# Attention's values and probabilities turned by transposing DMAs in a fused recurrent, attention and expert layer

## The diff under test

The value blocks of a tile are turned by four transposing DMAs once the projection is done (`vtrans`), into `vT`, in every tile. From t = 1 on the probabilities of each step are turned by a transposing DMA from `pb` to `pT`, which SyncE issues after the normalisation; at t = 0 TensorE still turns them. The buffers of probabilities go from three to four. From t = 1 on the second product of step j is done at the end of step j + 1, and that of step 15 inside the out-projection, which waits for the attention output by blocks of 128 tokens. The evictions of the second product move by one step on VectorE and ScalarE.

```diff
-    pb = [F2[:, i * 512:(i + 1) * 512] for i in range(3)]
-    ptv = [F2[:, 1536 + i * 768:1536 + (i + 1) * 768] for i in range(2)]
+    pb = [F2[:, i * 512:(i + 1) * 512] for i in range(4)]
+    pT = [F2[:, 2048 + i * 512:2048 + (i + 1) * 512] for i in range(4)]
+    vT = R3[:, 2048:4096].bitcast(BF16)
...
+        def vtrans(t):
+            sync.wait_ge(a_vv, t * 8 + 8)
+            sync.wait_ge(v_vd, t * 8 + 8)
+            for b in range(4):
+                sync.dma_start(out=vT[:, b * 1024:(b + 1) * 1024].rearrange("p (k n) -> p k n", n=128),
+                               in_=vt[:, b * 1024:(b + 1) * 1024], transpose=True).then_inc(s_vT[b], 16)
...
         load_x(2)
+        vtrans(0)
         for i in range(NE):
             load_e(i)
...
             load_m(m0 + 14)
-            ec(t, A_S0 + A_ATT + A_WO)
+            vtrans(t)
+            ec(t, 2 + A_S0)
+            for j in range(16):
+                sync.wait_ge(g_pn, t * 16 + j + 1)
+                sync.dma_start(out=pT[j % 4].rearrange("p (k n) -> p k n", n=128),
+                               in_=pb[j % 4], transpose=True).then_inc(s_pT[j % 4], 16)
+                ec(t, 2)
+            ec(t, A_WO)
...
+        def pv(t, j):
+            if j % 4 == 0:
+                pe.wait_ge(s_vT[j // 4], 16 * (t + 1))
+            if t == 0:
+                pe.wait_ge(v_ptv, j + 1)
+            else:
+                pe.wait_ge(s_pT[j % 4], 16 * (4 * (t - 1) + j // 4 + 1))
+            if j >= 2:
+                pe.wait_ge(v_o, t * 16 + j - 1)
+                pe.wait_ge(a_o, t * 16 + j - 1)
+            bo = bk[4 + j % 2]
+            for g in range(4):
+                mm = pe.matmul(bo[:, g * 128:(g + 1) * 128],
+                               vT[:, (2 * j + g // 2) * 128:(2 * j + g // 2 + 1) * 128],
+                               pT[j % 4][:, g * 128:(g + 1) * 128], start=True, stop=True)
+            mm.then_inc(p_o, 1)
...
         def att(t):
...
             for j in range(16):
                 if j + 2 < 16:
                     score(t, j + 2)
-                if t >= 1:
-                    ec(t, 1)
...
-                for p in range(2):
-                    pe.transpose(bb[:, 512 + p * 128:512 + (p + 1) * 128],
-                                 vt[:, (2 * j + p) * 128:(2 * j + p + 1) * 128], idb[:, :])
-                for g in range(4):
-                    mm = pe.transpose(bb[:, g * 128:(g + 1) * 128],
-                                      pb[j % 3][:, g * 128:(g + 1) * 128], idb[:, :])
...
+                ec(t, 2)
+                if j >= 1:
+                    pv(t, j - 1)
...
         def wo(t):
...
-                if u == 0:
-                    pe.wait_ge(v_o, t * 16 + 16)
-                    pe.wait_ge(a_o, t * 16 + 16)
+                if t >= 1 and u == 2:
+                    pv(t, 15)
+                    pe.wait_ge(a_p, t * 16 + 16)
...
+                if t >= 1 and half == 0:
+                    pe.wait_ge(v_o, t * 16 + 4 * tb + 4)
+                    pe.wait_ge(a_o, t * 16 + 4 * tb + 4)
...
-                if j >= 3:
-                    s.wait_ge(p_ptv, t * 16 + j - 2)
+                if j >= 4 and t == 0:
+                    s.wait_ge(p_ptv, j - 3)
+                elif j >= 4:
+                    s.wait_ge(s_pT[j % 4], 16 * (4 * (t - 1) + j // 4))
```

More of the change, by code:

```diff
@@ L151, in build_program @@
     s_t1, s_t2, s_wd, g_wd = sem("s_t1"), sem("s_t2"), sem("s_wd"), sem("g_wd")
+    s_vT = [sem(f"s_vT{i}") for i in range(4)]
+    s_pT = [sem(f"s_pT{i}") for i in range(4)]
     def opair(j, hl, r):
@@ L323, in pnorm @@
             gp.tensor_tensor(
-                pb[j % 3][:, :].rearrange("p (g n) -> p g n", n=128),
-                pb[j % 3][:, :].rearrange("p (g n) -> p g n", n=128),
+                pb[j % 4][:, :].rearrange("p (g n) -> p g n", n=128),
+                pb[j % 4][:, :].rearrange("p (g n) -> p g n", n=128),
                 sml[:, RS + (j % 2) * 4:RS + (j % 2) * 4 + 4].rearrange("p (g o) -> p g o", o=1)
@@ L579, in score, with att_first @@
             mm.then_inc(p_s, 1)
+        def pv(t, j):
[14 more added lines that the diff above has]
+            mm.then_inc(p_o, 1)
+        def att_first():
+            score(0, 0)
+            score(0, 1)
+            for j in range(16):
+                if j + 2 < 16:
+                    score(0, j + 2)
+                if j >= 2:
+                    pe.wait_ge(v_ptv, j - 1)
+                pe.wait_ge(g_pn, j + 1)
+                bb = bkb[2 + j % 2]
+                for g in range(4):
+                    mm = pe.transpose(bb[:, g * 128:(g + 1) * 128],
+                                      pb[j % 4][:, g * 128:(g + 1) * 128], idb[:, :])
+                mm.then_inc(p_ptv, 1)
+                if j < 8:
+                    wout(1, j)
+                pv(0, j)
         def att(t):
-            if t >= 1:
-                ec(t, A_S0 - 2)
+            ec(t, A_S0 - 2)
             score(t, 0)
-            if t >= 1:
-                ec(t, 1)
+            ec(t, 1)
             score(t, 1)
-            if t >= 1:
-                ec(t, 1)
+            ec(t, 1)
             for j in range(16):
@@ L629, in wo @@
                 tb, half = u // 2, u % 2
-                if u == 0:
-                    pe.wait_ge(v_o, t * 16 + 16)
-                    pe.wait_ge(a_o, t * 16 + 16)
+                if t >= 1 and u == 2:
+                    pv(t, 15)
+                    pe.wait_ge(a_p, t * 16 + 16)
+                if t == 0 and u == 0:
+                    pe.wait_ge(v_o, 16)
+                    pe.wait_ge(a_o, 16)
+                if t >= 1 and half == 0:
+                    pe.wait_ge(v_o, t * 16 + 4 * tb + 4)
+                    pe.wait_ge(a_o, t * 16 + 4 * tb + 4)
                 if t == 0 and u in (2, 3):
@@ L675, in pe_prog @@
         wq(0)
-        att(0)
+        att_first()
         t2(1, range(4))
@@ L831, in att @@
                 s.wait_ge(v_mx, t * 16 + j + 1)
-                if j >= 3:
-                    s.wait_ge(p_ptv, t * 16 + j - 2)
+                if j >= 4 and t == 0:
+                    s.wait_ge(p_ptv, j - 3)
+                elif j >= 4:
+                    s.wait_ge(s_pT[j % 4], 16 * (4 * (t - 1) + j // 4))
                 for g in range(4):
-                    r = s.activation(out=pb[j % 3][:, g * 128:(g + 1) * 128],
+                    r = s.activation(out=pb[j % 4][:, g * 128:(g + 1) * 128],
                                      in_=bk[j % 2][:, g * 128:(g + 1) * 128], func=AF.Exp,
@@ L839, in att @@
                 r.then_inc(a_p, 1)
-                if j >= 2:
-                    oev(t, j - 2)
+                if j >= 2 and t == 0 or j >= 3:
+                    oev(t, j - (2 if t == 0 else 3))
                 if t == 0:
@@ L851, in att @@
                         ln1_app(t + 1, j - 11)
-            oev(t, 14)
-            oev(t, 15)
+            for j in range(14 if t == 0 else 13, 16):
+                oev(t, j)
         def ln3_first():
@@ L1097, in att @@
                     oev(t, j - 1)
[L1098 to L1101, removed]
                 if t == 0:
+                    v.wait_ge(p_ptv, j + 1)
+                    if j >= 4:
+                        v.wait_ge(p_o, j - 3)
+                    v.tensor_copy(pT[j % 4], bkb[2 + j % 2][:, 0:512]).then_inc(v_ptv, 1)
                     if j == 8:
@@ L1114, in att @@
                 ec(t, 1)
-                if t >= 1:
-                    oev(t, j)
+                if t >= 1 and j >= 1:
+                    oev(t, j - 1)
             if t == 0:
@@ L1123, in wo @@
                 sl = slice(u * 512, (u + 1) * 512)
+                if t >= 1 and u == 2:
+                    oev(t, 15)
                 v.wait_ge(p_wo, t * 8 + u + 1)
```

## What the kernel has to compute

```python
x = x + recurrent(layernorm(x))            # W_in, alpha, beta, v, scan over tokens, W_out
y = layernorm(x)
h = rmsnorm(y)
q = (h @ Wq + bq).reshape(b, t, 16, 64)
k, v = split(((h @ Wdown + bdown) @ Wup + bup).reshape(b, t, 16, 128))
att = softmax(einsum('bthd,btgd->bthg', q, k) / 8)
out = einsum('bthg,btgd->bthd', att, v).reshape(b, t, 1024)
y = y + (out @ Wo + bo)
h2 = rmsnorm(y)
gate = softmax(h2 @ Wg + bg)               # 8 experts
x = x + y + einsum('btd,edf,bte->btf', h2, We, gate)
```

## Baseline

| what | before |
|---|---|
| time, median of three runs | 1953.08 us |
| the profiled execution's own time (its span on the slowest core) | 1950.4 us |
| TensorE matmul busy | 1847.7 us (95%) |
| VectorE / ScalarE / GpSimd busy | 1276.7 / 813.6 / 220.7 us |
| line 603, value transposes on TensorE | 256 |
| line 606, probability transposes on TensorE | 512 |
| expert weight load, 1 MB, issue to landing (median) | 5.8 us |
| DMA hardware queue, share of 16 engines | 45.0% |

### Profiler output for the unedited kernel

The page is one execution under the profiler, slowest core; times in us unless marked ns, Lnnn a source line. Parts: engine busy times, 40 slices in busy tenths (PEclk is TensorE's granted clock), DMA queues, the critical chain, the costliest instruction groups (busy, mean ns, idle before and its releaser), DMA issues.

```text
span 1950.4 us, 31199 instructions; the slowest of 8 cores (1940.5 to 1950.6 us)
## 1 busy us (share of the span) xinstructions
PE 1847.7 (95%) x10105; PEld 894.7 (46%) x10304; DVE 1276.7 (65%) x2229; ACT 813.6 (42%) x2233; POOL 220.7 (11%) x213
## 2 busy tenths in 40 slices
PE   4998569999999999999999999999999999999999
PEld 2443334544445544454444544454444544445444
DVE  2758658863678646886468746786467864587644
ACT  3446455521355343553435434444335534263200
POOL 4631211200002000120001100020000200011000
PEclk9999868999999999999999999999999999999999
DMA  8996974766363565436544384544745364633443
GB/s 277 342 334 132 131 136 120 189 168 237 130 186 118 155 233 166 137 131 193 196 151 152 109 259 151 158 146 123 246 166 151 117 191 158 170 109 130 143 153 136
DMA packets 98250, 332.97 MB, mean 171 GB/s; under 512 B 56480, under 2 KB 56480, under 8 KB 65056
## 3 DMA queue, kind: packets, MB, share of 16 engines
q1 hardware_dynamic: 92864, 284.04, 45.0%
q0 software_dynamic: 5232, 46.94, 10.7%
HBM read 303.97 MB, written 48.23 MB: 181 GB/s over the span
## 4 chain that ended last, share of the span: by engine, by line
PE 86%; DVE 4%; issue 4%; ACT 2%; DMA 2%; SPq 1%; DVEq 1%; POOL 1%; ACTq 0%; POOLq 0%
PE bank L395 42%; PE bank L454 15%; PE bank L436 5%; PE bank L540 5%; PE bank L638 5%; PE bank L486 5%; PE bank L619 2%; PE bank L576 2%; PE bank L606 1%; SPq L269 1%; PE bank L561 1%; PE bank L603 1%; DVE F L983 1%; PE bank L653 1%; DMA xs<-wall 1%
## 5 line engine op out<-in xcount | busy, mean ns | idle before, releaser
L395 PE MATMUL bank<-we,h2T 128*128 128x512 bf16 x3974 | 922.8, 379 | 9.6 <-DVE gat L1177 1.7
L950 DVE SCALAR_TENSOR_TENSOR xs<-bank,gat,xs 128x512 f32<-128x512 f32 x512 | 384.0, 750 | 351.6 <-PE bank L395 350.8
L395 PEld LDWEIGHTS bank<-we,h2T 128*128 128x128 bf16 x4096 | 387.0, 98 | 427.2 <-issue 11.1
L323 POOL TENSOR_TENSOR F<-F,sml 128x512 bf16<-128x512 bf16 x128 | 132.9, 1039 | 1415.4 <-DVE sml L1072 1415.4
L454 PE MATMUL bank<-F,wm 128*128 128x512 bf16 x1253 | 277.7, 380 | 4.2 <-ACT R L753 2.7
L835 ACT ACTIVATE F<-bank,sml 128x128 bf16<-128x128 f32 x512 | 181.2, 367 | 99.2 <-DVE sml L1064 98.2
L454 PEld LDWEIGHTS bank<-F,wm 128*128 128x128 bf16 x1280 | 125.4, 98 | 154.9 <-issue 5.3
L753 ACT ACTIVATE R<-bank,cpfs 128x512 f32<-128x512 f32 x64 | 43.9, 686 | 156.2 <-DVE F L983 122.5
L826 ACT ACTIVATE F<-bank 64x128 bf16<-64x128 f32 x224 | 61.2, 273 | 111.7 <-PE bank L619 109.5
L991 DVE SCALAR_TENSOR_TENSOR R<-R 128x512 f32<-128x512 f32 x64 | 48.0, 749 | 89.9 <-ACT R L759 89.9
L1045 DVE TENSOR_SCALAR kt<-bank,cphs 64x512 bf16<-64x512 f32 x128 | 89.6, 738 | 25.5 <-PE bank L561 23.1
(11 more groups left out here) (131 smaller groups left out, 1878.4 us busy)
## 6 DMA issues: line engine op xcount, KB each, us to landing
we<-wscr SPq DMA_DIRECT2D x128, 1024.0 KB, 5.8
wm<-wscr SPq DMA_DIRECT2D x84, 1024.0 KB, 5.4
wscr<-wall POOLq DMA_DIRECT2D x16, 1024.0 KB, 13.6
out<-xs SPq DMA_DIRECT2D x32, 512.0 KB, 7.8
xs<-wall POOLq DMA_DIRECT2D x14, 1024.0 KB, 9.8
xs<-x SPq DMA_DIRECT2D x7, 2048.0 KB, 8.7
we<-wall POOLq DMA_DIRECT2D x14, 1024.0 KB, 10.3
wscr<-wm SPq DMA_DIRECT2D x6, 1024.0 KB, 19.3
```

Source lines behind the costliest of these rows:

```text
L323: gp.tensor_tensor(pb[j % 3][:, :].rearrange("p (g n) -> p g n", n=128), pb[j % 3][:, :].rearrange("p (g n) -> p g n", n=128), sml[:, RS + ...
L395: mm = pe.matmul(b[:, :], hT[:, kc * 512 + tb * 128:kc * 512 + (tb + 1) * 128], we[ui % NE][:, kc * 512:(kc + 1) * 512], start=(kc == 0), ...
L950: v.scalar_tensor_tensor(dst, bk[6 + k % 2][:, :], gat[(t - 1) % 2][:, tb * 8 + e:tb * 8 + e + 1], dst, OP.mult, OP.add).then_inc(v_ec, 1)
```

## Forecast, written ahead of the run

From tile two on, attention was taken to be set by TensorE's chain of waits. The terms 38 + 10 + 2 - 10 - 8 - 3 = 29 us saved led from 1953.1 to 1924 us, range 1903 to 1953.

## On the chip

The edit cost 3.3% of the run time.

The change made the kernel slower. The median of four runs was 2024.62 us (2007.12, 2023.91, 2025.33 and 2161.43) against 1952.64 us, and the ratio is 1.0333 (95% interval 1.0289 to 1.0376). The profiled execution took 2025.33 us, with a span of 2023.1 us on its slowest core, core 6. Each of the eight cores became slower, by 36 to 77 us.

The account below looks back on a forecast made before the run.

Parts of the forecast that it names:

- Six transposes less per step are worth 0.34 us, 38 us over seven tiles: TensorE between a step's two expert blocks: without six transposes, 112 x 0.34 = 38 us saved over 16 steps and seven tiles.
- The wait for the normalisation in a tile's first step, 1.4 us a tile, goes: First step of a tile: the wait for GpSimd's normalisation should go with the later second product, 7 x 1.4 = 10 us saved.
- One to two microseconds of waiting at a tile's start, 10 us over seven tiles: Tile start: four value transposes, a load and the first probability transpose come together; 1 to 2 us, 10 us over seven tiles.
- In the first tile the values come late, 5 to 10 us lost: Tile one, t = 0: full DMA engines delay the values, 5 to 10 us lost against 2 us of value transposes spared.
- In the second tile, beside casts, 5 us: Tile two, t = 1: running beside weight casts, it may lose 5 us.
- The strongest way to the other side, every probability transpose waiting behind a whole load, 2066 us: DMA queue: transposes wait 10.5 us against 7.8, 2.7 us for each of 56 loads, 151 us, leaving 2066; slower overall 0.15.

## Looking back

### Why the prediction was wrong

The prediction was 1924 us, 29 us faster, with a range of 1903 to 1953; the kernel took 2024.62 us, 72 us slower than before. Two things made it so. In the first two tiles the DMA engines were full with casts of expert weights, and the small transposing DMAs that TensorE now waits for took up to 56 us to land: with the casts cut to a sixteenth the changed kernel took 1972.3 us, 52 us less. In the six other tiles four value transposes and two 1 MB loads stood ahead of the first probability transpose in SyncE's queue, and a wait of 5 to 6 us at the start of each tile, with the lower clock behind it, took back the whole saving: with the first two tiles as before the kernel still stood at 1.0098 of the time before, and with one load moved ahead of the value transposes and the other behind the first probability transposes at 0.9859. So the two weigh about the same: from 1.0333 to 1.0098 the first two tiles, from there to 0.9859 the order in SyncE's queue, 46 and 47 us of 1953.

- *Six transposes less per step are worth 0.34 us, 38 us over seven tiles.* Right. An undisturbed step went from 4.24 to 3.9 us. With value transposes left out altogether in six tiles and the first two as before, the kernel took 1924.36 us, 28.7 less: close to what 6 x 16 steps of 0.34 us give (33 us). That this time is also the predicted one is chance; it belongs to another kernel.
- *The wait for the normalisation in a tile's first step, 1.4 us a tile, goes.* Partly right: the first step shrank from 4.6 to 3.7 us, 0.9 us with 0.34 of it counted already. That is 4 us over seven tiles, where 10 were counted.
- *One to two microseconds of waiting at a tile's start, 10 us over seven tiles.* This step failed. It added up landing times, with one load, and did not write down the order in which SyncE issues: two loads stood there. The value transposes can't start before the last value is there, at the first score; they hold the queue 6.2 us, and a load that belonged to an earlier block waits behind them. The wait was 5.64 us in t = 4, plus 1 us of matmuls at the 1.2 GHz level behind it. Putting both loads behind the first two probability transposes moved the wait to the load (27.3 us in seven waits, 1.0053 of the time before); one load ahead of the value transposes and one behind took most of it away (0.9859 against 1.0098, some 46 us in six tiles). So the wait was one of order.
- *In the first tile the values come late, 5 to 10 us lost.* The mechanism was right and the size was not: 24.9 us in one wait, 23 us for the tile. The full DMA engines had been seen in the profile, a share of 1.12, but the delay was guessed from landings in later tiles, where no cast runs (4.7 us). Beside the casts the value transposes landed after a median of 35 us.
- *In the second tile, beside casts, 5 us.* This step failed too, and by far: 33 us on core 6 (103 to 122 us on the cores for a stretch that had taken 89). The casts are issued from inside the same sixteen steps, one at every fourth, and behind each of the four TensorE waited 6 to 8 us for a probability tile on the slowest core, at most 7.9 us on another one and at most 5.4 us on the six others. With the casts cut to a sixteenth these waits went, and the stretch took 85 to 90 us. The place of the casts could be read in GpSimd's program, where they stand between the normalisations.
- *The strongest way to the other side, every probability transpose waiting behind a whole load, 2066 us.* The size of the outcome was nearer to it than to the forecast, but the mechanism was not this one. In the steady steps a load stands ahead of every second transpose and TensorE hardly waits: steps of 3.9 us, landing after a median of 5.2 us. It priced each transpose as if it waited 10.5 us for the load and itself one after the other.

A rule of the Trainium skill bears on the first two tiles ("DMA: Bandwidth & Descriptors", Rules for kernel authors): queues of different issuing engines share the same 16 DMA engines and interleave. The trace agrees: from 199 to 260 us the queue of the casts and that of the transposes had shares of 55.0% and 58.6% of the same 16 engines. That it is the casts that delay the small transposes, to 35 us for 256 KB, is shown by the run with small casts. How they do it is not shown in full: the casts' packets had 32 KB and took 4.7 us each, those of the transposes 249 bytes, and the small casts changed bytes and packet size at once.

What stays open is whether the reordering brings the same with the first two tiles changed too, which was not tried. Nor was a kernel tried that turns only the probabilities by DMA and the values on TensorE.

### What to carry to other kernels

Moving work from an engine to a DMA turns engine time into latency, and the in-order program of the waiting engine pays each miss in full. So write down, for the tightest transfer, everything that its queue issues before it, with the time at which each item can be issued at the earliest, and do it for the start of a stage and not only for its steady step: here the steady steps gained 5 us a tile and one miss took 6 to 9. Take landing times from a stretch with the traffic of the place where the transfer will be; where other transfers keep the DMA engines at a share of 1, as the casts do in the first two tiles here, leave the old path or measure first.

### What the runs showed of the hardware

- A transposing DMA of 128x512 costs the issuing queue 1.19 us and one of 128x1024 1.33 us: issue is almost independent of size here. Four of 128x1024 together held the queue for 6.2 us at the start of t = 4, and for 7.96 us in the kernel with the loads split around them. Beside the casts a single one held it for up to 35.8 us.
- Beside casts of 1 MB from DRAM to DRAM, in packets of 32 KB that took 4.7 us each, a value transpose needed a median of 35 us to land; with the casts at a sixteenth and in packets of 512 bytes it needed at most 6.5 us.
- Behind a wait of 5.64 us the granted clock stood at 0.50 instead of 1.00 for 2.9 us, at a price of 1 us: this wait of TensorE cost more than its own length. With 11 waits for transposes (33.8 us) the expert matmuls were busy for 932.3 us, with waits of 3.6 us in all for 919.6.
